# Local layers: the token shift ahead of the feed-forward as a copy by DMA, with the moments and the normalization moved

## What was changed

The shift becomes two transfers on SyncE's queue into a new tile xs: 127 rows of x1 one partition down, and one row, the last of the tile before (zeros at the head of a sequence), which is sent a tile ahead. The two shift products and their constant matrices go. The moments move within VectorE's round from ahead of the additions and the rotary products to behind the rotary products. Normalizing moves from VectorE to ScalarE, as scale and bias of an activation, which needs one more GpSimd product, -mean x rstd; the GpSimd part moves from round 14 to round 15. TensorE's transpose of x no longer waits for the normalized tile.

```diff
-    Y, SHIFT, NORMALIZE, TURN_N, GATE, GELU, UP, HIDDEN, ADD_B2, Y2 = 13, 14, 15, 16, 17, 17, 18, 17, 16, 18
+    Y, MOMENTS, NORMALIZE, TURN_N, GATE, GELU, UP, HIDDEN, ADD_B2, Y2 = 13, 14, 15, 16, 17, 17, 18, 17, 16, 18
...
+        def shifted_tokens_there(eng, T):
+            eng.wait_ge(s_xs[T % 2], 2 * 16 * (T // 2 + 1))
...
@@ sync
-            for n in range(items):
+
+            def shift_values(n):
...
+            def shift_tokens(T):
+                sp.wait_ge(s["x1_full"], T + 1)
+                moved, k = slice(D // 2, D), T % 2
+                sp.dma_start(xs[1:P, k], x1[0:P - 1, T % 3, moved]).then_inc(s_xs[k], 16)
+                if T + 1 < tiles:
+                    first_of(T + 1)
+
+            def first_of(T):
+                if T >= 2:
+                    sp.wait_ge(s["fn"], T - 1)
+                before = x1[P - 1:P, (T - 1) % 3, D // 2:D] if T % WT else zeros[P - 1:P, 0:D // 2]
+                sp.dma_start(xs[0:1, T % 2], before).then_inc(s_xs[T % 2], 16)
+
+            first_of(0)
+            for i in rounds:
+                if is_item(i - V):
+                    shift_values(i - V)
+                if is_tile(i - Y):
+                    shift_tokens((i - Y) // NG)
@@ tensor
-                if T * NG + X - NORMALIZE >= 0:
-                    pe.wait_ge(s["fn"], (T * NG + X - SHIFT) // NG + 1)
                 pe.transpose(px, XF[:, t], ident[:]).then_inc(s["x_ps"], 1)
...
-            def shift_tokens(T):
-
-                pe.wait_ge(s["x1_full"], T + 1)
-                if T:
-                    pe.wait_ge(s["hidden"], T)
-                mm = pe.matmul(pshift, shift[:], x1[:, T % 3, D // 2:D], start=True, stop=(T % WT == 0))
-                if T % WT:
-                    mm = pe.matmul(pshift, last[P - 32:P, :], x1[P - 32:P, (T - 1) % 3, D // 2:D], start=False, stop=True)
-                mm.then_inc(s["shifted"], 1)
...
-                if is_tile(i - SHIFT):
-                    shift_tokens((i - SHIFT) // NG)
@@ scalar
+            def normalize(T):
+                shifted_tokens_there(act, T)
+                act.wait_ge(s["f_nmr"], T + 1)
+                if T:
+                    act.wait_ge(s["fnT_ps"], T)
+                act.activation(fn[:, 0:D // 2], x1[:, T % 3, 0:D // 2], ACT.Identity, bias=nmr[:], scale=rstd[:])
+                act.activation(fn[:, D // 2:D], xs[:, T % 2], ACT.Identity, bias=nmr[:], scale=rstd[:]).then_inc(s["fn"], 1)
...
                 if is_item(i - TURN_QK):
                     evacuate_qkT(i - TURN_QK)
+                if is_tile(i - NORMALIZE):
+                    normalize((i - NORMALIZE) // NG)
                 if is_item(i - O):
                     evacuate_oT(i - O)
@@ vector
             def moments(T):
                 dve.wait_ge(s["x1_full"], T + 1)
-                dve.bn_stats(stats[:, 0], x1[:, T % 3, 0:D // 2])
-                dve.wait_ge(s["shifted"], T + 1)
-                dve.bn_stats(stats[:, 1], pshift).then_inc(s["f_stats"], 1)
-                dve.wait_ge(s["f_stats"], T + 1)
+                dve.bn_stats(stats[:, 0], x1[:, T % 3, 0:D // 2]).then_inc(s["f_stats"], 1)
+                shifted_tokens_there(dve, T)
+                dve.bn_stats(stats[:, 1], xs[:, T % 2]).then_inc(s["f_stats"], 1)
+                if T:
+                    dve.wait_ge(s["f_nmr"], T)
+                dve.wait_ge(s["f_stats"], 2 * T + 2)
                 dve.bn_aggr(mv[:], stats[:].rearrange("p a c -> p (a c)")).then_inc(s["f_mv"], 1)
-
-            def normalize(T):
-                dve.wait_ge(s["f_rstd"], T + 1)
-                for src, f in ((x1[:, T % 3, 0:D // 2], slice(0, D // 2)), (pshift, slice(D // 2, D))):
-                    f = dve.scalar_tensor_tensor(fn[:, f], src, mv[:, 0:1], rstd[:].broadcast_to([P, D // 2]),
-                                                 ALU.subtract, ALU.mult)
-                f.then_inc(s["fn"], 1)
...
-                if is_tile(i - NORMALIZE):
-                    normalize((i - NORMALIZE) // NG)
                 if is_item(i - TURN_P):
                     evacuate_prT(i - TURN_P)
...
-                if is_tile(i - SHIFT):
-                    moments((i - SHIFT) // NG)
                 if is_tile(i - Y2):
                     add_y2((i - Y2) // NG)
...
+                if is_tile(i - MOMENTS):
+                    moments((i - MOMENTS) // NG)
                 if is_item(i - MAXIMA):
                     maxima(i - MAXIMA)
@@ gpsimd
                 pool.wait_ge(s["f_var"], T + 1)
+                if T:
+                    pool.wait_ge(s["fn"], T)
                 pool.tensor_tensor(rstd[:], vr[:], half[:], ALU.pow).then_inc(s["f_rstd"], 1)
+                pool.wait_ge(s["f_rstd"], T + 1)
+                pool.tensor_scalar(nmr[:], mv[:, 0:1], rstd[:], -1.0, ALU.mult, ALU.mult).then_inc(s["f_nmr"], 1)
...
-                if is_tile(i - SHIFT):
-                    deviation((i - SHIFT) // NG)
+                if is_tile(i - NORMALIZE):
+                    deviation((i - NORMALIZE) // NG)
```

More of the change, by code:

```diff
@@ L304, in __init__ @@
         self.masks, self.identb = tile("w_masks", [P, 2, P], BF16), tile("w_identb", [P, P], BF16)
-        self.shift, self.last = tile("w_shift", [P, P]), tile("w_last", [P, P])
         self.w = w
@@ L311, in loads @@
             [(self.scales[:, 0].rearrange("p j c -> p (j c)"), w["scales"][0].broadcast_to([P, 4 * WD])),
-             (self.rot0[:], w["rot"]), (self.masks[:], w["wmask"]), (self.identb[:], w["identb"]),
-             (self.shift[:], w["shift"]), (self.last[:], w["last"])]
+             (self.rot0[:], w["rot"]), (self.masks[:], w["wmask"]), (self.identb[:], w["identb"])]
 def windowed_layers(nc, XF, ident, w, held):
@@ L333, in windowed_layers @@
         wqkv, scales, rot0, masks, identb = held.wqkv, held.scales, held.rot0, held.masks, held.identb
-        shift, last = held.shift, held.last
         wo = m.sb("wo", [P, 2, INNER // P, D])
@@ L360, in windowed_layers @@
         stats, mv = m.sb("stats", [P, 2, 6]), m.sb("mv", [P, 2])
-        vr, rstd = m.sb("vr", [P, 1]), m.sb("rstd", [P, 1])
+        vr, rstd, nmr = m.sb("vr", [P, 1]), m.sb("rstd", [P, 1]), m.sb("nmr", [P, 1])
+        xs = m.sb("xs", [P, 2, D // 2])
         fn, fnT = m.sb("fn", [P, D]), m.sb("fnT", [P, P])
@@ L366, in windowed_layers @@
         psS, psO = m.ps("psS", [P, 2, 512]), m.ps("psO", [P, 2, 512])
-        px, py, pshift, pfnT, pgate = psF[:, 0:P], psF[:, 0:P], psF[:, 0:D // 2], psF[:, 0:P], psF
+        px, py, pfnT, pgate = psF[:, 0:P], psF[:, 0:P], psF[:, 0:P], psF
         py2 = psO[:, 1, 3 * P:4 * P]
@@ L373, in windowed_layers @@
             clamped logs guess gg xgg corr rinv qk_added qk_rot qkT qkT_sb scores maxes probs zs rz scaled prT_ps prT_sb pv
-            oT_sb y x1_full x1b shifted f_stats f_mv f_var f_rstd fn fnT_ps fnT_sb gate gelu up hidden y2 x2_full""".split()
+            oT_sb y x1_full x1b f_stats f_mv f_var f_rstd f_nmr fn fnT_ps fnT_sb gate gelu up hidden y2 x2_full""".split()
         s = {n: m.sem(n) for n in names}
@@ L377, in windowed_layers @@
         s_vs = [m.sem(f"vs{k}") for k in range(VS)]
+        s_xs = [m.sem(f"xs{k}") for k in range(2)]
         block = ctx.enter_context(nc.Block())
@@ L758, in add_y @@
                 dve.wait_ge(s["y"], T + 1)
-                if T >= 2:
-                    dve.wait_ge(s["shifted"], T - 1)
                 if T >= 3:
@@ L2305, in constants @@
     c["wmask"] = np.stack([first, m], 1).astype(bf16)
-    c["shift"] = np.eye(P, k=1, dtype=np.float32)
-    c["last"] = np.zeros((P, P), np.float32)
-    c["last"][P - 1, 0] = 1.0
     off = np.arange(3 * P)[None, :] - P - np.arange(P)[:, None]
```

## What the kernel has to compute

```python
DIM = 128; DEPTH = 6; HEADS = 16; DIM_HEAD = 64; WINDOW = 32
def shift_tokens(t):
    a, s = jnp.split(t, 2, -1)
    s = jnp.pad(s, ((0, 0), (1, 0), (0, 0)))[:, :-1]
    return jnp.concatenate([a, s], -1)
...
def ffn_layer(x, g, bln, W1, b1, W2, b2):
    mu = x.mean(-1, keepdims=True)
    var = ((x - mu) ** 2).mean(-1, keepdims=True)
    xn = (x - mu) / jnp.sqrt(var + 1e-05) * g + bln
    hg = xn @ W1 + b1
    a, gate = jnp.split(hg, 2, -1)
    return a * jax.nn.gelu(gate, approximate=False) @ W2 + b2
for i in range(DEPTH):
    x = attn_layer(shift_tokens(x), Wqkv[i], q_scale[i], k_scale[i], Wo[i]) + x
    x = ffn_layer(shift_tokens(x), ln_g[i], ln_b[i], W1[i], b1[i], W2[i], b2[i]) + x
```

## Where the time went without the edit

| | |
|---|---|
| measured, median of 3 | 1377.3 us (1375.52 to 1377.95) |
| profiled execution | 1377.61 us |
| its span, slowest core | 1375.8 us |
| spans of the 8 cores | 1362.5 to 1375.8 us |
| busy share of the span, slowest core | PE 81%, weight loads 57%, VectorE 71%, ScalarE 55%, GpSimd 40% |
| mean granted clock of TensorE | 0.892 |
| first and last transposed x of the local layers | 749.0 and 1291.5 us |

### Profiler output for the unedited kernel

How to read it: one execution, slowest core, us unless ns; L and a number is a source line. 1 busy time by engine, 2 the same in 40 slices (tenths; PEclk the granted TensorE clock), 3 DMA queues, 4 the chain that set the end, 5 groups by cost and what they waited for, 6 DMA issues and landing times. The chain is left out here.

```text
span 1375.8 us, 43233 instructions; the slowest of 8 cores (1362.5 to 1375.8 us)
## 1 busy us (share of the span) xinstructions
PE 1119.7 (81%) x16917; PEld 784.8 (57%) x16917; DVE 982.7 (71%) x2489; ACT 763.1 (55%) x1823; POOL 550.2 (40%) x907
## 2 busy tenths in 40 slices
PE   3746758589995813799997799989989999999985
PEld 1524537356653601466664476767767777777764
DVE  4379998677760574588883687878878878978851
ACT  1122322267663101577772477768867878778862
POOL 2123340111111010000000687868867878868850
PEclk9878869699997766799997799999999999999995
DMA  8231000000000001623311312112122122111100
GB/s 228 67 85 42 1 1 2 19 4 5 5 4 21 1 0 59 156 82 105 113 58 35 107 33 79 33 59 80 33 59 79 34 59 83 45 47 30 34 26 11
DMA packets 51205, 69.53 MB, mean 51 GB/s; under 512 B 12656, under 2 KB 42874, under 8 KB 50060
## 3 DMA queue, kind: packets, MB, share of 16 engines
q1 hardware_dynamic: 45436, 53.82, 13.9%
q10 hardware_dynamic: 5568, 12.95, 3.0%
HBM read 46.58 MB, written 4.13 MB: 37 GB/s over the span
## 5 line engine op out<-in xcount | busy, mean ns | idle before, releaser
L845 POOL TENSOR_TENSOR w_turned<-w_tc,w_tsn 128x512 f32<-128x512 f32 x120 | 152.7, 1273 | 8.3 <-DVE w_tsn L720 8.2
L457 PE MATMUL w_psQK<-w_wqkv,w_xsT 128*128 128x512 f32 x240 | 129.6, 623 | 9.7 <-DVE w_tsn L720 9.0
L1341 ACT ACTIVATE a_prT<-a_psE 128x512 f32<-128x512 f32 (+1 forms) x192 | 100.9, 579 | 63.6 <-PE a_psE L1184 62.5
L630 ACT ACTIVATE w_pr<-w_psS,w_nmax 128x64 f32<-128x64 f32 x480 | 111.3, 314 | 44.2 <-DVE w_nmax L735 41.2
L873 POOL TENSOR_TENSOR w_qk<-w_turned,w_rn 128x512 f32<-128x512 f32 x120 | 128.0, 1067 | 8.0
L1615 DVE CUSTOM_DVE_ANT_0 c_z<-c_ps,c_bt 128x1024 f32<-128x1024 f32 x80 | 97.1, 1215 | 13.5 <-DMA c_bt<-bias 13.3
L1589 ACT ACTIVATE c_pr<-c_z,c_nmax 128x1024 f32<-128x1024 f32 x80 | 91.2, 1141 | 25.1 <-DVE c_nmax L1615 24.8
L742 DVE TENSOR_REDUCE w_zs<-w_pr 128x4 f32<-128x256 f32 x120 | 49.3, 411 | 69.9 <-ACT w_pr L630 69.7
L717 DVE TENSOR_TENSOR w_tc<-w_psQK,w_rot 128x512 f32<-128x512 f32 x120 | 81.9, 682 | 16.1 <-ACT w_sq L598 15.6
L598 ACT ACTIVATE w_sq<-w_psQK 128x512 f32<-128x512 f32 x120 | 72.1, 601 | 37.9 <-PE w_psQK L457 36.7
L828 POOL MEMSET w_qkT<- 128x512 f32 x1 | 0.5, 524 | 224.2 <-POOLq L74 224.2
(11 more groups left out here) (348 smaller groups left out, 2963.0 us busy)
## 6 DMA issues: line engine op xcount, KB each, us to landing
c_bt<-bias SPq DMA_DIRECT2D x16, 768.0 KB
w_vs<-w_v SPq DMA_DIRECT2D x120, 96.0 KB, 2.1
w_wqkv<-Wqkv_dram ACTq DMA_DIRECT2D x4, 1536.0 KB, 7.9
w_vs<-w_v SPq DMA_DIRECT2D x96, 32.0 KB, 1.9
V<-x_dram SPq DMA_DIRECT2D x4, 512.0 KB, 6.8
ln_w1T<-e_w1T_dram SPq DMA_DIRECT2D x1, 2048.0 KB
ln_w<-e_w_dram SPq DMA_DIRECT2D x1, 2048.0 KB
qst<-a_rows SPq DMA_DIRECT2D x128, 2.2 KB
```

The lines of the kernel that those rows point to most:

```text
L457: pe.matmul(psQK[:], xsT[:, WIN + t * P:WIN + (t + 1) * P], wqkv[:, b, u, 0:2 * GW], start=True, stop=True)\
L630: e = act.activation(pr[:, n % PR, c, keys], psS[:, c, keys], ACT.Exp, bias=nmax[:, n % 2, c, f:f + 1])
L845: pool.tensor_tensor(turned[:, n % 3], tc[:, n % 2].rearrange(flat), tsn[:, n % 2].rearrange(flat), ALU.add)\
L1341: act.activation(prT[:, j % 2, u, 0:width], psE[n % BANKS][:, 0:width], ACT.Exp).then_inc(s["probs"], 1)
```

## Timing with the edit

Run time went up by 2.0%.

The changed kernel takes 1404.9 us (median of 4, 1403.1 to 1410.9; a fifth execution took 1398.0) against 1377.6 us on the same chip: ratio 1.0195, 95% interval 1.0153 to 1.0237. That is 28 us slower, outside the range of the prediction.

A forecast was written before the change was run, and what follows sets the result against it. The prediction took a ring of projection, squaring and rotary products in the local layers as the bound, with TensorE's queue about as long. Gains and losses nearly cancel: 30 x 0.05 = 1.5 us faster, 1376 us, range 1365 to 1388.

The forecast's parts named there:

- TensorE's queue is back to back, and the removal of the shift products frees it: Local layers: TensorE works almost back to back; without the two shift products ahead of it, y2 gains 0.62 us.
- its rival: Strongest way to slower: GpSimd, normalization, oT, x set every tile's next projection, 0.3 us x 30 = 9 us; slower 0.39.
- The round with the moments gains nothing, 0.2 us of delay against 0.2 of slack: VectorE: product gains some 0.4 us, moments cost 0.64 ahead of the maxima; moments end 0.2 us later, so no gain.
- The normalization costs ScalarE an estimated 0.55 us: ScalarE takes over normalizing ahead of evacuating oT and the next x; 0.55 us, from half-tile copies of 0.26 and 0.27.
- The next projection gets its x up to 0.3 us later, a loss in some tiles and a gain in others: Next round: ScalarE's normalization, waiting for GpSimd, may delay x up to 0.3 us; gain or loss of 0.3 by tile.
- The copy is hidden: Shifted tokens' DMA copy: some 2.1 us, issued about 4 us before it is read, so it should cost nothing.
- Costs are 30 times the cost of one tile: Whole kernel: per-tile effects multiplied by 30 tiles, -0.05 us each giving 1.5 us, or 0.3 us each giving 9 us.

## Looking back

### Why the prediction was wrong

The prediction was 1376 us, no change, with 1365 to 1388 as its range; the changed kernel takes 1404.9 us against 1377.6, a ratio of 1.0195 (1.0153 to 1.0237).

**The main cause** is an order, not an amount of work: GpSimd makes the deviation and the new product -mean x rstd behind the scaling of the probabilities. That scaling waits for VectorE's reciprocal, which stands behind moments and maxima, so the deviation starts 1.5 us after its input is there. ScalarE's normalization starts late by that, and the evacuation of oT (the attention's output, transposed) stands behind it; TensorE's next transpose of probabilities goes into the same PSUM tile and waits, 27.2 us in all against 1.2 before. With the deviation moved to the head of GpSimd's round and everything else of the change kept, the kernel took 1379.6 us, and 25 of the 28 us were gone (ratio 1.0015, 0.9996 to 1.0035). In a median tile that order is worth 0.61 us, 18 us in 29 tiles. With that order the kernel still has a gain and a loss of the change that about cancel: its median tile is shorter than before (18.31 against 18.56 us), and the tiles around the loads of weights are longer.

Step by step:

- *TensorE's queue is back to back, and the removal of the shift products frees it.* Right as a reading: on core 3 TensorE was busy 481 of 500 us, and the round with the moments, counted from one start of ScalarE's squaring of a projection to the next, became shorter. But a full queue is also one in which a new gap costs in full: with the deviation moved, the wait for oT fell by 18 us and the rounds with it by 18 us. The prediction used that only as its rival.
- *The round with the moments gains nothing, 0.2 us of delay against 0.2 of slack.* Wrong in size: that round went from 4.80 to 4.46 us, a gain of 0.34. With the moments behind the maxima it was 4.08 us, so the gain ahead of them is 0.72 us and not the 0.4 that the prediction counted, and their place costs 0.38 us and not 0.64. Half of that is the late copy: with the transfers issued earlier the round was 4.27.
- *The normalization costs ScalarE an estimated 0.55 us.* Too little: it takes 0.44 + 0.42 us, the second starting 0.35 us after the first, 0.77 us in all. The estimate came from activations without a scale or bias from a tile; the right row was the exponential with its bias, 314 ns for one of the same shape. The Trainium skill, ScalarE: Activation LUTs, section What ACT_TABLE_LOAD costs, puts an activation whose bias comes from a tile at 280 ns + 0.833 ns per column, 93 ns more for each further operand of that kind, and says that activations back to back overlap by 93 ns. By that, an estimate for 64 columns and two such operands is 426 ns, and the trace agrees with its 440 and 425 ns, the second starting 0.35 us after the first. The size did not decide the outcome, though. The kernel before with two such activations added in the same place, where they waited for nothing, took 1378.6 us, ratio 1.0012 (0.9996 to 1.0028).
- *The next projection gets its x up to 0.3 us later, a loss in some tiles and a gain in others.* This step failed. The chain was the right one: GpSimd, normalization, oT, x. But the prediction priced its last link, x, and passed over the link before it, the wait of TensorE's transpose of the probabilities for oT. That wait was 0.88 us in the tile read and 27.2 us in all, and the round in which it stands, from the squares of a tile's last item to those of the next tile's first, grew from 3.92 to 4.56 us: a loss of 0.64 in the median tile, where the prediction had 0.3 up or down. With oT evacuated ahead of the normalization, GpSimd's order left as it was, the kernel took 1385.2 us. The prediction gave this chain as its strongest way to be slower, with 9 us; the kernel became slower by 28.
- *The copy is hidden.* Wrong, in its start and in its length. The start was counted from the addition that makes x1 and not from the issue. SyncE works through its queue in order here, and the transfers stood behind those of the values, which wait for ScalarE: on core 3 they were issued 2.2 us after that addition (median). The length was taken as 2.1 us: in the tile of the changed kernel that was read, the first transfer was issued at 1258.61, and the moments' second operation, at 1262.07, 3.5 us later, still had to wait a little for it (it started 0.27 us after the first operation, 0.13 us where no copy was awaited). The late copy makes the moments about 0.16 us longer in most tiles and 1.2 to 1.7 us longer in four of 30. With the transfers issued ahead of the values', these waits were gone and the kernel took 1391.2 us, 14 less (ratio 1.0124, 1.0092 to 1.0156; by the ratios to the kernel before on the same chip, 10 less). The Trainium skill, DMA: Bandwidth & Descriptors, section Rules for kernel authors, says to issue a DMA early and wait for it late; the waiting was late here, the issuing was not, and these 10 to 14 us are what the rule is worth in this kernel.
- *Costs are 30 times the cost of one tile.* Wrong, and this hid the size. The median tile lost only 0.32 us, which is 8 us in 25 tiles and by itself about the prediction's 9 us for 30, while those 25 lost 18.7 us. The other 11 us lie in few tiles, mostly around the loads of weights. In one of them TensorE was busy only 1.38 and 1.37 of 2 us and its granted clock fell from 1.00 to 0.50, where it held 1.00 before; by the mean clock over the 25 tiles (0.989 before, 0.975 after) it can account for at most 7 of the 11 us, an estimate. What makes those tiles long was not settled. With the deviation moved to the head of GpSimd's round, 8 of these 11 us stayed. With the normalization on GpSimd none did (the clock was 0.997, though the median tile was longer); that points to ScalarE having it, late or not, and is not shown.

Late copy and late deviation are, within the noise, two costs that add: taken away one by one they gave back 14 and 25 us (10 and 25 by the ratios), and together 35 (34), which left a kernel of 1369.7 us (ratio 0.9951, 0.9933 to 0.9969). So the change has a gain of some 7 us in it, which its order of work buried under 35.

### What to carry to other kernels

When work moves to another engine, ask for each operation what stands ahead of it in that engine's queue and what that waits for, and then who waits for the operation right behind it; here a small product behind an unrelated slow wait cost a full engine 0.6 us per tile. Count a transfer from the moment when its queue gets to issue it, not from when its data are ready. Where the matmul queue is full, count a gap in full. And compare whole stretches besides median tiles: more than half of the loss in 25 tiles (11 of 18.7 us) lay in few of them.

### What the runs showed of the hardware

- A GpSimd operation on one column costs nearly as much as one on sixteen. Groups of the kernel after (busy us, mean ns):

```profile
L901 POOL TENSOR_TENSOR w_rstd<-w_vr,w_half 128x1 f32<-128x1 f32 x30 | 17.0, 567 | 2.5
...
L903 POOL TENSOR_SCALAR w_nmr<-w_mv,w_rstd 128x1 f32<-128x1 f32 x30 | 7.9, 265 | 3.1
L897 POOL TENSOR_SCALAR w_vr<-w_mv 128x1 f32<-128x1 f32 x30 | 6.7, 222 | 17.7 <-DVE w_mv L790 15.3
```

  The clamp of 16 columns takes 255 ns, and the whole chain of three here about 1.25 us, from 1264.12 to 1265.36.
- The transfer of a single row took SyncE longer to issue (0.87 to 0.93 us in most tiles) than the one of 127 rows ahead of it (0.62 us).
- VectorE's first normalizing operation took 277 to 1244 ns for the same shape in the kernel before, with a median of 1056; the second, which reads PSUM, took 270 to 281 ns. So the price of the first in one tile says little about the next.
